# Latent attention: the absorbed query in five matmuls, with 64 repeated query rows

**Profile.** How to read it: one execution, slowest core, us unless ns; L and a number is a source line. 1 busy time by engine, 2 the same in 40 slices (tenths; PEclk the granted TensorE clock), 3 DMA queues, 4 the chain that set the end, 5 groups by cost and what they waited for, 6 DMA issues and landing times.

```text
span 1771.3 us, 40789 instructions
## 1 busy us (share of the span) xinstructions
PE 1645.3 (93%) x14528; PEld 1446.0 (82%) x14528; DVE 1430.8 (81%) x3682; ACT 1166.9 (66%) x2940; POOL 845.0 (48%) x720
## 2 busy tenths in 40 slices
PE   7999998879998888899999999999999998988995
PEld 6999986648866666699999999999999997765884
DVE  5777756859956966699999999999999997786995
ACT  5777664426644544488888888888888885532663
POOL 5744432248854542544554454444554441224874
PEclk8999999989999999899999999999999999998998
DMA  5000009432339000111111111111111103402333
GB/s 179 25 1 1 1 19 369 135 101 42 53 54 299 12 2 2 36 37 36 33 37 37 37 34 52 37 37 34 34 37 36 25 19 117 181 2 88 48 51 73
DMA packets 64181, 108.80 MB, mean 61 GB/s; under 512 B 8688, under 2 KB 47728, under 8 KB 61552
## 3 DMA queue, kind: packets, MB, share of 16 engines
q1 hardware_dynamic: 55104, 94.56, 17.1%
q0 software_dynamic: 8160, 10.29, 3.7%
q10 hardware_dynamic: 720, 1.35, 0.2%
HBM read 56.53 MB, written 32.87 MB: 50 GB/s over the span
## 4 chain that ended last, share of the span: by engine, by line
PE 71%; DVE 15%; issue 4%; ACT 4%; DMA 3%; POOL 2%; SPq 0%; DVEq 0%; ACTq 0%; POOLq 0%
PE bank L100 58%; PE bank L2693 10%; DVE a_t L707 1%; DVE d_nm L1441 1%; PE bank L1937 1%; DVE a_t L704 1%; DVE d_nm L1440 1%; DMA g_sums<-g_y,g_xs 1%; DMA c_sums<-c_y,c_xs 1%; POOL c_rows L1802 1%; PE bank L505 1%; PE bank L1909 1%; DVE tiny L133 1%; DVE b_nm L1441 1%; ACT a_OT_hi L614 0%
## 5 line engine op out<-in xcount | busy, mean ns | idle before, releaser
L2870 DVE TENSOR_REDUCE e_st<-bank 128x1 f32<-128x496 f32 (+2 forms) x512 | 285.0, 570 | 43.6 <-PE bank L100 43.2
L2813 ACT CAST e_PT_hi<-bank 128x512 fp32r<-128x512 f32 (+1 forms) x448 | 249.6, 559 | 94.3 <-PE bank L2693 92.8
L2793 ACT ACTIVATE e_P<-bank,e_st 128x496 f32<-128x496 f32 (+2 forms) x512 | 306.4, 609 | 0.1
L2893 DVE TENSOR_TENSOR e_PT_lo<-bank,e_PT_hi 128x512 fp32r<-128x512 f32 (+1 forms) x448 | 287.8, 643 | 7.8 <-ACT e_PT_hi L2813 6.5
L2693 PE MATMUL bank<-ident,e_P 128*128 128x128 f32 (+1 forms) x1664 | 254.4, 272 | 3.7 <-DVE e_PT_lo L2893 3.7
L100 PE MATMUL bank<-e_PT_hi,e_kv 128*128 128x256 f32 (+1 forms) x832 | 226.2, 299 | 0.0
L2693 PEld LDWEIGHTS bank<-ident,e_P 128*128 128x128 f32 (+1 forms) x1664 | 200.2, 140 | 20.4 <-issue 2.9
L100 PE MATMUL bank<-e_PT_lo,e_kv 128*128 128x256 f32 (+1 forms) x832 | 209.7, 279 | 0.0
L100 PE MATMUL bank<-e_KT,e_qk_hi 128*128 128x496 f32 (+2 forms) x512 | 201.4, 393 | 5.3 <-ACT e_P L2793 4.3
L100 PE MATMUL bank<-e_KT,e_qk_lo 128*128 128x496 f32 (+2 forms) x512 | 178.4, 348 | 0.0
L100 PEld LDWEIGHTS bank<-e_PT_lo,e_kv 128*128 128x128 f32 (+1 forms) x832 | 157.0, 189 | 0.0
(11 more groups left out here) (491 smaller groups left out, 5192.6 us busy)
## 6 DMA issues: line engine op xcount, KB each, us to landing
c_wall<-in_c_w SPq DMA_DIRECT2D x8, 1536.0 KB, 18.7
g_wall<-in_g_w SPq DMA_DIRECT2D x8, 1536.0 KB, 19.7
c_rows<-normed SPq DMA_DIRECT2D x9, 1040.0 KB, 12.1
g_rows<-normed SPq DMA_DIRECT2D x9, 1040.0 KB, 12.9
x_in<-x_in SPq DMA_DIRECT2D x128, 64.0 KB
normed<-x_in SPq DMA_DIRECT2D x128, 64.0 KB
e_stage<-in_e_w SPq DMA_DIRECT2D x16, 416.0 KB, 3.4
c_xs<-c_rows SPq DMA_DIRECT2D x23, 130.0 KB
```

The lines of the kernel that those rows point to most:

```text
L2793: act.activation(Pm[u % 2][:, i, STARTS[j]:STARTS[j] + n], bank[score_bank[j]][:, 0:n], ACT.Exp, bias=s[:, i, 4:5], accum_out=s[:, i, j:j ...
L2813: act.copy(PT[at % PT_BUFS][0][0:rows, 0:n, :], bank[tb_bank[at % 2]][0:rows, 0:n * SEQ].rearrange("p (c n) -> p c n", c=n)).then_inc(*pt_ ...
L2870: last = dve.tensor_reduce(s[:, i, j:j + 1], bank[score_bank[j]][:, 0:PIECES[j]], AX.X, ALU.max)
L2893: dve.tensor_tensor(lo, bank[tb_bank[at % 2]][0:rows, 0:n * SEQ].rearrange("p (c n) -> p c n", c=n), hi.bitcast(F32), ALU.subtract).then_i ...
```

**Old kernel.**

| | before |
|---|---|
| median of 3 runs, us | 1777.88 |
| the profiled execution's own time, us | 1772.51 |
| its span, us | 1771.3 |
| mean granted TensorE clock | 0.975 |
| TensorE matmul busy, us (share) | 1645.3 (93%) |
| TensorE weight load busy, us (share) | 1446.0 (82%) |
| VectorE busy, us (share) | 1430.8 (81%) |
| ScalarE busy, us (share) | 1166.9 (66%) |
| GpSimd busy, us (share) | 845.0 (48%) |
| share of the chain that ended last: TensorE / VectorE | 71% / 15% |

**Task.**

```python
def _L1_xattn_ref(hidden_q, kv_c, Wq, w_kc_q, w_kc_kv, W_qr, W_kr, Wo):
    # hidden_q (4, 256, 256), kv_c (4, 1601, 64), 16 heads
    q_hk = (hidden_q @ Wq.T).reshape(Bv, Sv, H, K)
    q_big = jnp.einsum('bshk,hkq->bshq', q_hk, w_kc_q)          # 192 per head
    q_big = _apply_rope(q_big, sin_q[None, :, None, :], cos_q[None, :, None, :])
    kv_r = _apply_rope(kv_c, sin_k[None], cos_k[None])
    q_r = jnp.einsum('bshq,hqr->bhsr', q_big, W_qr)
    k_r = jnp.einsum('bld,hdr->bhlr', kv_r, W_kr)
    scores = jnp.einsum('bhsr,bhlr->bhsl', q_r, k_r)
    attn = jax.nn.softmax(scores, axis=-1)
    ctx_c = jnp.einsum('bhsl,bld->bhsd', attn, kv_r)
    ctx_lat = jnp.einsum('bhsd,hkd->bhsk', ctx_c, w_kc_kv)
    ctx = ctx_lat.transpose(0, 2, 1, 3).reshape(Bv, Sv, H * K)
    return ctx @ Wo.T
```

**Patch.** The rows of c = 1 hold the same 64 weight rows twice. Now the upper 64 rows of `w2_lo[:, 1]` hold the weights' hi part and the lower 64 their remainder, while `qr_lo[:, 1]` holds the query's remainder in rows 0 to 63 and the query itself in rows 64 to 127. The second block then takes two matmuls in place of three. ScalarE copies the 64 query rows (`repeat_z`), once for each step, between the third and the fourth exponential of the first half, and twice before the loop. `upper_r` gets a copy of 64 by 128 once for each head. VectorE's and GpSimd's subtractions are divided into two, one of them over 64 rows.

```diff
             def upper_r(self, h, o):
...
-                act.copy(self.w2[h % 2][0][:], o[:, 0:2 * P].rearrange("p (c n) -> p c n", c=2)).then_inc(*self.w2_hi.up())
+                hi, lo = self.w2[h % 2]
+                act.copy(hi[:], o[:, 0:2 * P].rearrange("p (c n) -> p c n", c=2))
+                act.copy(lo[0:LAT, 1, :], o[0:LAT, P:2 * P]).then_inc(*self.w2_hi.up())
...
+            def repeat_z(self, m):
+
+                act.wait_ge(*self.q_roped.at(m + 1))
+                if m >= 2:
+                    act.wait_ge(*self.q_absorbed.at(m - 1))
+                act.copy(self.qr[m % 2][1][LAT:P, 1, :], self.r1[m % 2][0:LAT, 1, :]).then_inc(*self.z_twice.up())
...
             def lower_r(self, h, o):
...
-                dve.tensor_tensor(lo[:], o[:, 0:2 * P].rearrange("p (c n) -> p c n", c=2), hi[:].bitcast(F32),
-                                  ALU.subtract).then_inc(*self.w2_lo.up())
+                for rows, c in ((slice(0, P), 0), (slice(LAT, P), 1)):
+                    last = dve.tensor_tensor(lo[rows, c, :], o[rows, c * P:(c + 1) * P], hi[rows, c, :].bitcast(F32), ALU.subtract)
+                last.then_inc(*self.w2_lo.up())
...
             def split_z(self, m):
...
-                pool.tensor_tensor(lo[:], self.r1[m % 2], hi[:].bitcast(F32), ALU.subtract).then_inc(*self.z_lo.up())
+                for rows, c in ((slice(0, P), 0), (slice(0, LAT), 1)):
+                    last = pool.tensor_tensor(lo[rows, c, :], self.r1[m % 2][rows, c, :], hi[rows, c, :].bitcast(F32), ALU.subtract)
+                last.then_inc(*self.z_lo.up())
...
                     def absorb_q(m):
...
                         pe.wait_ge(*z_lo.at(m + 1))
+                        pe.wait_ge(*latent.z_twice.at(m + 1))
                         pe.wait_ge(*w2_lo.at(h + 1))
                         o = aux_bank()
-                        for c in range(2):
-                            last = mm3(o[:, 0:SEQ], [x[:, c, :] for x in w2[h % 2]], (z[0][:, c, :], z[1][:, c, :]),
-                                       c == 0, c == 1)
-                        last.then_inc(*q_absorbed.up())
+                        hi, lo = w2[h % 2]
+                        mm3(o[:, 0:SEQ], (hi[:, 0, :], lo[:, 0, :]), (z[0][:, 0, :], z[1][:, 0, :]), True, False)
+                        mm(o[:, 0:SEQ], hi[:, 1, :], z[0][:, 1, :], False, False)
+                        mm(o[:, 0:SEQ], lo[:, 1, :], z[1][:, 1, :], False, True).then_inc(*q_absorbed.up())
                         free[0] = qk_lo.at(m + 1)
...
                     act.wait_ge(*before)
+                    latent.repeat_z(0)
                     upper_qk(0)
                     upper_o(0)
+                    latent.repeat_z(1)
                     for i in range(N + 3):
...
                         exponential(u, 0, 2)
+                        if i >= 1 and i + 1 < N:
+                            latent.repeat_z(i + 1)
                         exponential(u, 0, 3)
                         keep_context(w)
```

More of the change, by code:

```diff
@@ L2296, in __init__ @@
                 self.k_turned, self.k_kept, self.padded = S_("k_turned"), S_("k_kept"), S_("padded")
+                self.z_twice = signal("hT_kept")
                 self.q_swapped = [signal(f"xs_in{i}") for i in range(2)]
```

**Predicted.** TensorE was taken to set the pace; its wait for ScalarE's delayed query, less the saved matmul, gave 0 to 8.5 us over 64 steps. Likeliest was a loss near 4 us, one opening copy included: 1782 us, range 1772 to 1789.

**Outcome.** The edit cost 1.2% of the run time.

The changed kernel takes 1801.17 us (median of 4 runs, 1795.4 to 1804.91) against 1778.54 us before (median of 4): slower by 22.6 us, ratio 1.012 with a 95% interval of 1.0098 to 1.0142.

The account below looks back on a forecast made before the run.

Parts of the forecast that it names:

- What bounds the kernel there: Between 900 and 1000 us TensorE sets the pace, busy throughout; ScalarE's free seventh lies late in a step, the added work early.
- What goes away: One of six matmuls of each absorbed query, neighbours 0.11 to 0.12 us apart: at most about 7.5 us over 64 steps.
- The price of the copy: ScalarE's 64 by 256 copy before the last of four first exponentials: 0.26 to 0.39 us, neighbours overlapping by about 0.1 us.
- The slack: Between the end of the projected query's copy and the absorption's first weight load: at most 0.14 us.
- The sum: TensorE waits 0.12 to 0.25 us per step at the absorption; less 0.12 us saved, net 0.0 to 0.13 us.
- The later copies: ScalarE's later copy of the absorbed query also starts late, with little room before the next scores; no size given.
- The strongest way to the other side: The repeat, reading SBUF, fits the slack, TensorE never waits, whole saving arrives: 1771 us; faster by over 0.2% had 0.25.

**Why the prediction was wrong.**

The prediction was that the kernel would get slower, at 1782 us and in a range of 1772 to 1789 us. It did get slower, by 22.6 us to 1801.17 us (ratio 1.012, 1.0098 to 1.0142). The direction and the mechanism hold, and the size failed, in two terms of the sum: the price of the added copy, above all, and the slack ahead of the absorption.

**The main cause.** ScalarE's repeat of 64 query rows stands on the chain that ends with the kept projected query. The absorbing matmuls reuse that query's bank, so TensorE waits for it: its weight loads stood idle for 0.47 us ahead of the absorption in 61 of 64 steps, where before the change they stood idle in only one step. With the copy alone added at that place, and all six matmuls kept, the kernel took 1810.29 us against 1780.83 us. With the same copy moved to where ScalarE idles it took 1780.59 us. With the repeats of the loop given to GpSimd and the five matmuls kept it took 1768.57 us against 1778.91 us, faster than before. So the five products are sound, and the place of their helper cost the time.

**What bounds the kernel there.** The prediction said that TensorE sets the pace, and that ScalarE's free time lies late in the step and doesn't help an early operation. This held. Before the change TensorE was busy for all of 100 us in the middle of the loop, after it for 98.2 us. The same copy costs about 29 us early and nothing measurable late.

**What goes away.** One matmul a step, put at 0.11 to 0.12 us and 7.5 us in all. This held: with GpSimd's repeats the loop took 727.2 us in place of 734.8 us, 0.12 us a step.

**The price of the copy: the first failed step.** The prediction put ScalarE's added copy at 0.26 to 0.39 us a step, from a cast of the same shape (0.36 us), with an overlap of 0.1 us taken off at the low end. The trace shows 0.40 us for the copy; from the start of the accumulator read in front of it to the start of the exponential behind it 0.60 us were added; and the chain to the kept query grew by 0.54 us in the step that was read, from 4.07 to 4.61 us (median over the loop 0.55 us). The assumed overlap was the error, twice over: the copy has none of its own, and it takes away the one that its two neighbours had. It starts 0.03 us after the read has ended, and the exponential 0.03 us after the copy's end, where before the exponential started 0.13 us before the end of the read: 0.40 + 0.03 + 0.03 + 0.13 is the 0.60 us, but for rounding. This copy reads rows 0 to 63 and writes rows 64 to 127. In the kernel before there was a model for it. The context copy of 64 rows, also from rows 0 to 63 into rows 64 to 127, starts at 965.95 behind a copy that ends at 965.93, and ends at 966.31, 0.03 us before the next copy starts at 966.34. The copy of 64 folded weight rows, which stays in rows 0 to 63, starts before the cast in front of it is over:

```profile
729.09 0.37 ACT L2448 CAST e_wf_hi<-bank 128x256 fp32r<-128x256 f32 x1 [4.44 <-PE bank L100]
729.36 0.37 ACT L2449 CAST e_wf_lo<-bank 64x256 fp32r<-64x256 f32 x1
...
965.53 0.40 ACT L2802 CAST e_cx_hi<-bank 128x256 fp32r<-128x256 f32 x1
965.95 0.36 ACT L2803 CAST e_cx_lo<-bank 64x256 fp32r<-64x256 f32 x1
```

The Trainium skill, in VectorE: DVE Perf Modes, section Two Vector instructions with no wait between them, describes a model in which an instruction is held until all earlier ones have finished when its output starts in another group of 32 partitions than the last output into that memory, or an input in another than the last one read from there. It is stated for VectorE; ScalarE's rows here would fit it. The copies that cross from rows 0 to 63 into rows 64 to 127, and the instructions right behind them, don't overlap what is in front: 64 of 64 context copies of the kernel before start 0.01 us after its end, and 62 of 62 repeats in the loop of the changed kernel 0.02 us after it. The 64-row copies that stay in rows 0 to 63 do overlap, by 0.10 us: 16 of 16 for the folded output weights, and 16 of 16 for the folded query weights that the change adds. The source isn't the reason, since the context copy reads PSUM like the weight copies, and the repeat reads SBUF. That it is the rows wasn't tried by itself. The Trainium skill, in ScalarE: Activation LUTs, section What ACT_TABLE_LOAD costs, gives 186 ns plus 0.833 ns per column for an ACTIVATE with immediate scale and bias, and about 93 ns of overlap between neighbours. For 256 columns that is an estimate of 0.40 us, which the trace bears out; the overlap shows between the folded weight casts, 0.10 us, and not around the repeat.

With only 32 of the 256 columns copied, the copy took 0.22 us, the kernel 1790.5 us and its loop 744.4 us. Against the full width's 756.8 us over 63 steps, about 0.2 of the 0.35 us net loss a step goes with the width. The rest doesn't.

**The slack: the second failed step.** The prediction counted 0.14 us a step as free: the time between the end of the kept query's copy (966.93) and the first weight load of the absorption (967.07). But where TensorE really waits, in the changed kernel, the load still follows the end of the copy by 0.12 us (979.54 to 979.66; median of all steps 0.11 us). That much is hand-over and can't be used up. On the other hand the step that was read is one with a short gap: the median over the 64 steps before the change is 0.19 us. So about 0.08 us a step was free, and not 0.14.

**The sum, mended.** 0.55 us more on ScalarE's chain, less 0.08 us of slack, is a wait of 0.47 us, as measured; less 0.12 us for the matmul it is 0.35 us a step. Measured are 0.35 us a step by the loop (756.8 against 734.8 us over 63 steps), 22.0 us. The prediction had a wait of 0.12 to 0.25 us and 0.0 to 0.13 us net. The same sum for the copy of 32 columns, whose chain grew by 0.37 us, gives 0.17 us, and 0.15 us were measured (744.4 against 734.8 us).

**The later copies.** The prediction said that ScalarE's later operations would also come late, with little room. This held more strongly than it was put. When the query was kept ahead of the context copies, TensorE no longer waited at the absorption. Instead VectorE waited 0.35 us for the context copy, and TensorE waited for VectorE's remainders ahead of the context product and of the next transposes; the kernel still took 1796.17 us against 1778.91 us. It is ScalarE's whole chain in this part of the step that is tight, not one hand-over.

**The strongest way to the other side**, that the copy would fit into the slack and give 1771 us, failed since 0.55 us don't fit into 0.08. With the loop's copies off ScalarE the kernel did reach 1768.57 us.

**What to carry to other kernels.**

Before a small operation is put on an engine "with time to spare", follow that engine from where it last idled to the product that the bounding engine takes from it; an operation ahead of that product costs its length and the overlap that it breaks, less the slack; one in the idle time cost nothing here, at the same amount of work. Here a helper copy moved to the engine that has slack on its own chain turned 22.6 us of loss into about 10 us of gain. And take the slack as the gap less the hand-over that a real wait shows, over many steps and not from one: here 0.19 us less 0.11.

**What the runs showed of the hardware.**

- ScalarE doesn't overlap a copy from rows 0 to 63 into rows 64 to 127 with either neighbour: a 0.40 us copy adds 0.60 us between an accumulator read and the exponential behind it. The gaps are 0.02 to 0.03 us on both sides of each of the 62 repeats in the loop, while 64-row copies that stay in rows 0 to 63 overlap the cast in front by 0.10 us. That the rows are the reason is read from the traces and wasn't tried by itself.
- A weight load of TensorE that waits for a ScalarE copy starts 0.11 us (median) after the copy's end.
- GpSimd makes the same copy of 64 by 256 in SBUF in 0.39 us, as fast as ScalarE with 0.40 us.
- Two subtractions of 256 columns in place of one of 512 cost GpSimd 1.43 us in place of 1.29 us, though the second has only 64 rows.
